# One iteration order for another on all engines of an attention and expert kernel

### What is the reference?

```python
xn = layernorm(x)                                   # (2, 512, 256)
# attention branch, 16 heads of 128
q, k, v = [silu(conv4(xn @ W)) for W in (Wq, Wk, Wv)]
g = -exp(A_log) * softplus(xn @ Wfa @ Wfb + dt_bias)
beta = sigmoid(xn @ Wb)
q, k = l2norm(q) * 128**-0.5, l2norm(k)
for t in range(T):                                  # per head, S is 128 x 128
    S = S * exp(g[t])[:, None]
    u = (v[t] - k[t] @ S) * beta[t]
    S = S + outer(k[t], u)
    o[t] = q[t] @ S
s = (rmsnorm(o, o_norm_w) * sigmoid(xn @ Wga @ Wgb)) @ Wo
# expert branch, 64 experts of inner size 64, top 8
w = top8_softmax(xn @ gate_w.T)
f = sum_e w[:, e] * (silu(xn @ gate_e) * (xn @ up_e)) @ down_e
f = f + sigmoid(xn @ sh_gate1.T) * shared_expert(xn)
out = x + s * silu(f)
```

### Which lines change?

The same steps with the same waits run in other lists, and in other iterations, on SyncE (all loads), TensorE, VectorE, ScalarE and GpSimd. No step's own code is changed. ScalarE's list has both SiLU steps of a cycle (`silu_kq` and `silu_v`) behind one another, with the expert SiLU beside them; before, `silu_v` stood behind `gate_exp`. The side steps stand in iterations 0 to 8 instead of 0 to 3. The 16 expert units are no longer at one fixed place of a cycle: each half of a unit has its own place. Weight loads have their own places too. The diff, with the lists of VectorE, GpSimd and most of SyncE left out:

```diff
-                units(load_projections, i, {0: 1})
-                units(load_gate_up, i, {0: 0})
...
-                once(send_route, i, 1)
...
-                units(load_projections, i, {4: 2, 5: 3, 6: 4, 7: 5, 8: 6, 9: 7, 10: 8, 11: 9, 12: 10, 13: 11, 14: 12, 15: 13, 16: 14, 17: 15})
-                units(load_gate_up, i, {4: 4, 5: 5, 6: 6})
...
+                units(load_projections, i, {3: 1, 6: 2, 8: 4, 14: 7, 25: 15})
+                units(load_down, i, {0: 0, 2: 1, 4: 2, 10: 4, 16: 6, 29: 13})
+                units(load_out, i, {3: 1, 16: 5, 29: 14})
...
+                once(send_route, i, 3)
...
+            for i in range(HEADS + 7):
+                units(expert_gate_up, i, {13: 9}, 0)
+                units(expert_down, i, {21: 15})
+                run(grow, i - 6, 1)
+                units(expert_down, i, {11: 5})
+                units(expert_gate_up, i, {11: 7}, 1)
+                units(expert_gate_up, i, {9: 5}, 0)
+                run(project_v, i - 3, 0)
+                units(expert_gate_up, i, {15: 11, 18: 14}, 1)
+                units(expert_down, i, {18: 11})
+                run(old, i - 6, 2)
+                run(level, i - 5, 5)
+                run(inv_w, i - 5, 3)
+                units(expert_gate_up, i, {4: 0, 14: 10, 18: 14}, 0)
+                run(project_v, i - 3, 1)
+                units(expert_gate_up, i, {5: 1, 8: 4}, 0)
+                units(expert_down, i, {8: 2, 16: 10})
+                units(expert_gate_up, i, {4: 0, 14: 10}, 1)
+                once(betas, i, 3)
+                units(expert_gate_up, i, {17: 13, 19: 15}, 1)
+                once(turn_route, i, 3)
+                units(expert_gate_up, i, {15: 11, 17: 13}, 0)
+                run(solve, i - 6, 2)
+                units(expert_gate_up, i, {6: 2, 9: 5, 13: 9}, 1)
+                units(expert_gate_up, i, {7: 3, 11: 7}, 0)
+                units(expert_down, i, {10: 4, 19: 12})
+                run(inv_t, i - 5, 3)
+                run(level, i - 5, 6)
+                units(expert_down, i, {14: 8})
+                run(grow, i - 6, 2)
+                run(inv_w, i - 5, 4)
+                run(project_k, i - 3, 0)
+                run(old, i - 6, 3)
+                run(inv_t, i - 5, 4)
+                run(norms, i - 4)
+                run(level, i - 4, 0)
+                run(out_project, i - 7)
+                run(solve, i - 6, 3)
+                run(project_k, i - 3, 1)
+                run(inv_w, i - 5, 5)
+                units(expert_down, i, {7: 1})
+                run(read_out, i - 6)
...
+                run(turn_o, i - 6)
+                run(turn_k, i - 5)
+                run(project_q, i - 3)
+                run(solve, i - 5, 0)
+                run(inv_w, i - 4, 1)
+                run(level, i - 4, 3)
+                run(inv_t, i - 4, 1)
+                run(grow, i - 5, 0)
+                units(expert_down, i, {19: 13})
+                run(project_z, i - 3)
+                units(expert_down, i, {9: 3})
+                run(old, i - 5, 1)
+                units(expert_down, i, {6: 0, 12: 6, 15: 9})
+                run(inv_w, i - 4, 2)
+                units(expert_gate_up, i, {6: 3}, 1)
+                units(expert_down, i, {13: 7})
                 once(router, i, 0)
-                once(shared_gate_up, i, 0)
-                once(betas, i, 0)
-                once(clear_sums, i, 0)
-                run(turn_k, i - 5)
-                run(inv_w, i - 4, 1)
-                run(solve, i - 5, 0)
-                run(project_q, i - 3)
-                run(inv_t, i - 4, 1)
-                run(level, i - 4, 2)
-                run(grow, i - 5, 0)
-                run(out_project, i - 6)
-                run(project_z, i - 3)
-                run(old, i - 5, 1)
-                run(level, i - 4, 3)
-                run(inv_w, i - 4, 2)
+                units(expert_gate_up, i, {5: 2}, 0)
...
-                units(expert_gate_up, i, {3: 0, 4: 1, 5: 2, 6: 3, 7: 4, 8: 5, 9: 6, 10: 7, 11: 8, 12: 9, 13: 10, 14: 11, 15: 12, 16: 13, 17: 14, 18: 15}, 0)
...
-                units(expert_down, i, {4: 0, 5: 1, 6: 2, 7: 3, 8: 4, 9: 5, 10: 6, 11: 7, 12: 8, 13: 9, 14: 10, 15: 11, 16: 12, 17: 13, 18: 14, 19: 15})
...
@@ -1339,44 +1380,50 @@
-            for i in range(HEADS + 7):
+            for i in range(HEADS + 12):
+                run(log_n, i - 10)
+                run(quads, i - 11)
+                run(copy_u, i - 12, 3)
+                run(copy_w, i - 11, 5)
+                run(gate_exp, i - 10)
+                run(half_n, i - 10)
+                run(out_square, i - 12)
+                run(copy_x, i - 11)
+                run(out_log, i - 12)
+                run(out_rms, i - 12)
+                run(tap_k, i - 9)
+                run(copy_w, i - 11, 6)
+                run(copy_v, i - 10)
+                run(copy_o, i - 12)
+                run(copy_k, i - 11)
+                run(tap_q, i - 9)
+                run(copy_u, i - 11, 0)
+                run(copy_w, i - 10, 1)
+                run(plus_z, i - 9)
+                run(copy_w, i - 10, 2)
+                run(gate_plus, i - 9)
+                run(copy_u, i - 11, 1)
+                run(exp_e, i - 9)
+                run(silu_kq, i - 9)
+                run(copy_w, i - 10, 3)
+                units(expert_silu, i, {24: 15})
+                run(tap_v, i - 8)
+                run(copy_u, i - 11, 2)
+                units(expert_silu, i, {14: 5, 21: 12})
+                once(route_exp, i, 4)
+                units(expert_silu, i, {11: 2, 15: 6, 19: 10})
+                once(shared_silu, i, 0)
+                once(copy_ga, i, 6)
+                run(square, i - 9)
+                units(expert_silu, i, {18: 9})
+                once(gates, i, 8)
+                units(expert_silu, i, {9: 0, 10: 1, 17: 8, 20: 11, 23: 14})
                 once(copy_fa, i, 0)
-                once(copy_ga, i, 0)
-                once(route_exp, i, 0)
-                run(copy_w, i - 6, 3)
-                run(copy_u, i - 7, 2)
-                run(silu_kq, i - 5)
-                run(square, i - 5)
-                units(expert_silu, i, {5: 0, 6: 1, 7: 2, 8: 3, 9: 4, 10: 5, 11: 6, 12: 7, 13: 8, 14: 9, 15: 10, 16: 11, 17: 12, 18: 13, 19: 14, 20: 15})
-                run(copy_w, i - 6, 4)
-                once(shared_silu, i, 1)
-                once(gates, i, 1)
-                once(copy_route, i, 2)
-                run(log_n, i - 5)
-                run(copy_u, i - 7, 3)
-                run(quads, i - 6)
-                run(half_n, i - 5)
-                run(copy_w, i - 6, 5)
-                run(out_square, i - 7)
-                run(out_log, i - 7)
-                run(out_rms, i - 7)
-                run(copy_x, i - 6)
-                run(tap_k, i - 4)
-                run(copy_w, i - 6, 6)
-                run(copy_v, i - 5)
-                run(copy_o, i - 7)
-                run(gate_exp, i - 5)
-                run(silu_v, i - 4)
-                run(copy_w, i - 5, 1)
-                run(copy_k, i - 6)
-                run(copy_u, i - 6, 0)
-                run(tap_q, i - 4)
-                run(plus_z, i - 4)
-                run(copy_w, i - 5, 2)
-                run(copy_u, i - 6, 1)
-                run(gate_plus, i - 4)
-                run(exp_e, i - 4)
-                run(tap_v, i - 3)
+                units(expert_silu, i, {12: 3, 16: 7})
+                run(silu_v, i - 9)
+                units(expert_silu, i, {13: 4, 22: 13})
+                run(copy_w, i - 10, 4)
+                once(copy_route, i, 8)
             table(SILU)
             ac.wait_ge(end_v, 1)
```

More of the change, by code:

```diff
@@ new lines, in _ @@
+            for i in range(HEADS + 14):
+                units(load_out, i, {1: 0, 14: 3, 23: 9, 28: 12})
+                units(load_projections, i, {3: 1, 6: 2, 8: 4, 14: 7, 25: 15})
+                units(load_down, i, {0: 0, 2: 1, 4: 2, 10: 4, 16: 6, 29: 13})
+                units(load_out, i, {3: 1, 16: 5, 29: 14})
+                units(load_gate_up, i, {4: 3, 8: 5, 9: 6, 15: 9, 22: 12, 23: 13, 24: 15})
+                units(load_route, i, {7: 2, 11: 3, 12: 4, 13: 6, 18: 8, 21: 9, 28: 15})
+                units(load_projections, i, {6: 3, 23: 13})
+                units(load_out, i, {11: 2, 21: 7})
+                units(load_down, i, {13: 5, 23: 11})
+                units(load_out, i, {23: 10})
+                units(load_projections, i, {21: 11})
+                units(load_gate_up, i, {6: 4})
+                units(load_down, i, {21: 7})
+                units(load_route, i, {21: 10})
+                once(send_route, i, 3)
+                units(load_route, i, {4: 0, 6: 1, 12: 5, 14: 7, 25: 12, 26: 13})
+                units(load_out, i, {14: 4, 18: 6, 24: 11, 28: 13})
+                units(load_projections, i, {9: 5, 15: 8, 19: 10, 22: 12})
+                units(load_down, i, {9: 3, 21: 8, 22: 9, 27: 12, 29: 14})
+                units(load_gate_up, i, {1: 0, 2: 1, 11: 7, 12: 8, 17: 10, 19: 11, 23: 14})
```

(164 more changed lines are left out.)

30 lines of the change are left out of this document (removed).

### What did one profiled run look like?

How to read it: one execution, slowest core, us unless ns; L and a number is a source line. 1 busy time by engine, 2 the same in 40 slices (tenths; PEclk the granted TensorE clock), 3 DMA queues, 4 the chain that set the end, 5 groups by cost and what they waited for, 6 DMA issues and landing times.

```text
span 452.4 us, 24021 instructions; the slowest of 8 cores (448.4 to 452.4 us)
## 1 busy us (share of the span) xinstructions
PE 394.2 (87%) x9875; PEld 289.8 (64%) x9875; DVE 324.5 (72%) x1097; ACT 322.1 (71%) x692; POOL 153.4 (34%) x267
## 2 busy tenths in 40 slices
PE   0868899999999989988999999999999999887873
PEld 0624566767676767666776767676767677765641
DVE  2346777878788778787887876887878788775412
ACT  3277868787878868787878787797878787861312
POOL 2004434343443343333434342443443343433000
PEclk9998999999999999999999998999999999998655
DMA  7922131304050403122221304041212000000000
GB/s 209 304 57 92 52 84 51 86 7 141 3 143 5 131 15 109 38 70 77 64 84 45 103 5 141 4 113 35 63 38 62 3 17 4 17 4 14 4 0 12
DMA packets 15484, 28.35 MB, mean 63 GB/s; under 512 B 1680, under 2 KB 9104, under 8 KB 15376
## 3 DMA queue, kind: packets, MB, share of 16 engines
q1 hardware_dynamic: 15376, 26.81, 20.2%
HBM read 26.64 MB, written 0.16 MB: 59 GB/s over the span
## 4 chain that ended last, share of the span: by engine, by line
PE 67%; issue 13%; ACT 10%; DVE 7%; DMA 1%; POOL 1%; ACTq 0%; DVEq 0%; POOLq 0%
PE FB L412 8%; PE FB L624 6%; PE FB L420 5%; PE IA L536 5%; PE CHB L583 5%; PE LV L480 5%; PE ACC L632 3%; ACT L1131 3%; PE IA L512 3%; PE LV L466 3%; PE CHB L593 3%; PE CHB L572 2%; PE IA L526 2%; PE IA L502 2%; PE LV L439 2%
## 5 line engine op out<-in xcount | busy, mean ns | idle before, releaser
L1131 ACT ACT_TABLE_LOAD x84 | 107.8, 1283 | 2.2 <-PEq L1532 0.7
L1414 POOL TENSOR_TENSOR kq<-kq,tot 128x256 f32<-128x256 f32 x96 | 66.5, 693 | 104.7 <-PE LV L480 100.2
L836 DVE TENSOR_TENSOR KpQ<-KpQ,tot 128x320 f32<-128x320 f32 x96 | 59.7, 622 | 3.2 <-PE LV L480 1.7
L769 DVE SCALAR_TENSOR_TENSOR act_v<-FB,wpc,act_v 128x511 f32<-128x511 f32 (+2 forms) x48 | 35.6, 742 | 21.3 <-ACT act_v L1174 21.2
L480 PE MATMUL LV<-KpQ,kq 128*32 128x16 f32 (+1 forms) x2560 | 37.9, 189 | 2.6 <-issue 2.3
L536 PE MATMUL IA<-TP,Ws 32*32 32x16 f32 x2048 | 29.0, 181 | 12.5 <-ACT Ws L1221 12.5
L1399 POOL TENSOR_TENSOR tot<-tot 128x160 f32<-128x160 f32 (+2 forms) x96 | 37.6, 392 | 3.8
L1262 ACT ACTIVATE U<-CHB,scal 128x128 f32<-128x128 f32 x64 | 23.4, 366 | 20.1 <-PE CHB L583 19.9
L412 PE MATMUL FB<-xT,wpc 128*128 128x512 f32 x64 | 37.3, 668 | 0.0
L761 DVE SCALAR_TENSOR_TENSOR kq<-FB,wpc,kq 128x511 f32<-128x511 f32 (+2 forms) x48 | 35.1, 731 | 0.6
L536 PEld LDWEIGHTS IA<-TP,Ws 32*32 32x32 f32 x2048 | 22.6, 108 | 20.0 <-ACT Ws L1221 15.6
(11 more groups left out here) (175 smaller groups left out, 923.1 us busy)
## 6 DMA issues: line engine op xcount, KB each, us to landing
wpc<-wproj SPq DMA_DIRECT2D x16, 518.0 KB, 4.2
gu<-wgu SPq DMA_DIRECT2D x16, 512.0 KB, 3.8
dw<-wdown SPq DMA_DIRECT2D x16, 256.0 KB, 3.3
wo<-wout SPq DMA_DIRECT2D x16, 128.0 KB, 4.1
wbc<-route_rows SPq DMA_DIRECT2D x32, 64.0 KB, 3.1
xw<-x SPq DMA_DIRECT2D x1, 512.0 KB, 6.2
pro<-wab SPq DMA_DIRECT2D x1, 256.0 KB, 6.9
mask<-masks SPq DMA_DIRECT2D x1, 224.0 KB, 9.0
```

The source lines that it names most:

```text
L769: stt(act_v(u)[:, j:SEQ], FB[2][:, 0:SEQ - j], tap_of(u, 2, TAPS - 1 - j), act_v(u)[:, j:SEQ], ALU.mult, ALU.add).then_inc(done[f"conv_v{j ...
L836: tt(q, q, by.to_broadcast([P, (EXT - lo) // (2 * s), s]), ALU.mult).then_inc(done[f"queries{l}"], 1)
L1131: ac.preload_act_table_set(name)
L1414: tt(k, k, by.to_broadcast([P, hi // (2 * s), s]), ALU.mult).then_inc(done[f"keys{l}"], 1)
```

### What were the times without the change?

| | before |
|---|---|
| median of 3 runs | 455.59 us |
| the profiled execution's own time | 454.21 us |
| its span (slowest core) | 452.4 us |
| TensorE busy with matmuls | 394.2 us, 87% of the span |
| VectorE busy | 324.5 us, 72% |
| ScalarE busy | 322.1 us, 71% |
| GpSimd busy | 153.4 us, 34% |
| ScalarE table loads | 84, 107.8 us in all |
| chain that ended last | TensorE 67%, issue 13%, ScalarE 10%, VectorE 7% |

### What was predicted before the run?

The prediction took TensorE to bound the kernel, with 394 us of matmuls unchanged. Its terms summed as 455.6 - 5 (wait for the copy) - 2 (prologue) - 1 (end) = 447.6 us, range 440 to 456 us.

### What happened to the run time?

The kernel now needs 3.9% less time.

The changed kernel took 436.66 us in the median of 3 runs (436.33 to 438.05), against 455.59 us before. The ratio is 0.9605, with a 95% interval of 0.9564 to 0.9646: 4% faster, 18.9 us.

The account below looks back on a forecast made before the run.

Parts of the forecast that it names:

- TensorE bounds the kernel: Steady cycle of about 24.5 us: TensorE matmuls busy 22.65 us, ScalarE 19.11 us and VectorE 19.22 us of work.
- The table loads taken away are off the path: ScalarE: one load of 1.28 us fewer in each of 16 cycles, about 20 us, nearly all off the path.
- TensorE's one wait, 11.2 us for the level 1 copy on ScalarE, is half regained because the copy stands clear of the load and the SiLU of v: Inverse step: TensorE's 14 waits for the copy of Ws, 11.2 us in all; about half, 5 us, counted as gained.
- the term of 5 us: Gain counted from TensorE's wait for the copy of Ws in the inverse: about half of 11.2 us.
- The fear behind the halving: ScalarE's level 4 copy, now behind the square and the SiLU of v, may give some of the gain back.
- What the waits list leaves out counts for nothing: In the steady cycles the sum counted only the wait for the copy of Ws, with no term for other gaps.
- The side steps in the prologue give 2 us: Prologue: TensorE idle for 9.0 us; side steps spread over the first projections give back 2 us.
- The end gives 1 us: End: TensorE idle for 5.07 of 20 us at clock 0.59; the last head's recurrence is a chain; 1 us gained.
- The way to the slower side: expert units in uneven places leave some cycles without cover: Inverse steps: 0.8 us of new wait in each of 16 cycles, giving 463 us; chance of slower 0.19.

### Why was the prediction wrong?

The forecast was 447.6 us with a range of 440 to 456 us. The kernel came to 436.66 us, faster as forecast and 3.3 us below the range.

The main cause of the gain: with the new lists of all engines TensorE no longer waits in each cycle for the copy on ScalarE that level 1 of the triangular inverse needs, and no wait of that size comes in its place. "Cycle" is here the time from the softplus step of one head to that of the next, and all figures are of the median core unless said otherwise. The 13 cycles from head 2 to head 15 take 299.9 us instead of 315.1 us. TensorE's gaps in them fell from 18.3 to 7.5 us. The wait of 0.84 us for the level 1 copy, 10.9 us over 13 cycles, is gone, and so are about 3.3 us of stops inside groups of matmuls, while 3.4 us of waits for VectorE came in, each at most 0.5 us, ahead of the turning of the output.

Two kinds of runs show it. With one needless table load put right ahead of that copy in each cycle of the changed kernel the wait was back (17.2 us in 14 times) and the kernel took 459.58 us, so the whole gain was gone. And it takes the fit of the lists, not ScalarE's alone: with ScalarE's list alone put back the changed kernel took 543.06 us, and with ScalarE's new list alone (its expert SiLU at one fixed place) the kernel before took 546.88 us. Moving the one SiLU that stood in the way brought nothing (454.91 against 454.31 us) or a loss (477.47 us). Which of the lists of TensorE, VectorE, GpSimd and SyncE have to go with it was not tested one by one.

Point by point:

- **TensorE bounds the kernel.** Right. It was busy for 94% of the 13 cycles before and is for 97% now. The forecast took 22.65 of 24.5 us, 92%, from one of the least busy stretches of that length.
- **The table loads taken away are off the path.** Right. ScalarE's busy time fell by 18.4 us, and a kernel with 69 loads instead of 84, by the move of one SiLU and with all else in its old place, took 454.91 us beside 454.31 us. Where a load stands does matter: one load more in each cycle, right ahead of the level 1 copy, cost the changed kernel 21.6 us; the cycle itself grew by 1.21 of the 1.28 us, and a lower clock did the rest. The Trainium skill, "ScalarE: Activation LUTs", section "What ACT_TABLE_LOAD costs", gives about 1283 ns for a load, which this trace has, and about 1380 ns of drain beside it. Here the next step starts 0.01 us behind a load, so the measured 1.28 us is what counts.
- **TensorE's one wait, 11.2 us for the level 1 copy on ScalarE, is half regained because the copy stands clear of the load and the SiLU of v.** This is the step that failed, in size and in part of its reason. All of the wait was regained, and the term of 5 us measured 15.2 us over the 13 cycles, of which about 1.5 us is work that moved behind head 15. The fear behind the halving was that the level 4 copy would give time back. It was well founded for the old lists: with the SiLU of v moved ahead of that copy alone, the wait moved to exactly it, about 1 us a cycle. In the changed kernel ScalarE is free 0.99 us before that copy's input comes, and TensorE has a key projection and a recurrence step between the two level 4 steps, which keep it busy for 0.9 us beyond the copy's end; the old list had only the norms there. I had read each engine's list by itself, and a copy's slack is a property of all lists together.
- **What the waits list leaves out counts for nothing.** This term is missing from the sum without a reason. Of the 18.3 us without a matmul in the 13 cycles the one wait was 10.9 us. Of the other 7.4 us, 3.3 us of stops went, but 3.4 us of waits for VectorE came in. Besides this the matmuls themselves covered 4.4 us less, 1.5 us of it the work that moved.
- **The side steps in the prologue give 2 us.** The mechanism was right, the size too small. Everything ahead of head 2 gained 4.2 us, and with the side steps put back at the head of the lists the kernel lost 4.4 us. The spread is narrower than passes 0 to 8 make it look: on TensorE they stand in passes 0 to 4, and ScalarE's new loop numbers the same work five passes higher.
- **The end gives 1 us.** It gave 3.8 us from head 15 on, with about 1.5 us more work in it. The gaps between matmuls there fell from 12.3 to 10.0 us. No run took this part by itself, so which moves did it stays open.
- **The way to the slower side: expert units in uneven places leave some cycles without cover.** This was misread. The end of one pass of the loop and the top of the next adjoin, so each cycle holds both gate and up halves of one unit, and only the down steps, 1.0 us each, fall unevenly. At their shortest, cycles with none of them take 22.0 to 22.5 us, with one 22.9 to 23.4 us, with two 23.7 to 23.8 us; before, each cycle had one and took 23.8 us. A cycle that lacks one is shorter by the missing work and does not wait.
- **Not foreseen: the cores lie further apart.** In the profiled executions they lay within 4.0 us and now lie within 15.6 us, and the slowest sets the time: the median core gained 23.3 us and the slowest 16.1 us. This pair makes the spread look larger than it is. In 35 other executions of the kernel before the slowest core stood 1.2 to 6.5 us over the median core, 3.8 us in the median of them; in the three of the changed kernel it was 8.5, 8.0 and 3.2 us. So without the spread, which the sum had left out, the kernel would have been still further below the range.

What stays open: the smallest set of moves that has the gain. Two moves on TensorE and ScalarE got 0.8% (451.49 us); the changed kernel got 4%.

### What carries over to other kernels?

When engines run fixed lists against each other, don't price a move by the wait that it removes. Look for the step that will wait next, and for what the other engine has to run there: the same SiLU, moved alone or with one step of TensorE, handed a wait of 0.6 to 1 us from level 1 to level 4, to the read-out and to level 5. The wait can come through a third engine: with the old list on ScalarE alone, a late SiLU held up VectorE, and VectorE held up TensorE for 2.2 us a cycle. Take lists from a tuned set together or not at all; one list out of its set cost 92 to 106 us here. And hold a waits list against the whole gap time of several cycles: its largest line held 10.9 of 18.3 us here, and a single stretch of 24.5 us would have made it 0.84 of 1.85.

### What did the runs show of the hardware?

**The clock fell in kernels that never idled long.** With the SiLU of v ahead of the level 4 copy TensorE had no gap over 1.31 us between heads 2 and 15, and yet its granted clock was 0.50, the lower of the two levels (1.2 GHz), for 32.4 us of that stretch on the median core. In the stretch before such a fall it was busy for 25.77 of 28 us. With ScalarE's new list alone, and gaps up to 1.45 us, it was at half for 90.5 us. With the SiLU behind the copy, gaps of up to 1.31 us too, it was not on the median core, and neither was it on the slowest core of the changed kernel, with gaps of up to 1.67 us. So one wait's length does not tell the two apart, and what does is open. The Trainium skill, "TensorE: Matmul & The Clock Gate", section "What's actually happening", says "the default state is throttled, and activity releases the throttle"; the traces agree so far as the two kernels with the most gap time in that stretch (53.8 and 46.6 us, the two swaps of ScalarE's list) lost the most clock, and differ where the SiLU ahead of the copy, with 17.4 us of gaps, lost 32.4 us and the kernel before, with 18.3 us, lost none. The falling clock is the larger part of why a single move that only shifted a wait could cost 19 us (ratio 1.0407).

**Stops inside a group of matmuls.** On its slowest core the changed kernel stood still for 1.5 to 1.7 us three times in the middle of an inverse step, each time in a group of matmuls of one source line, where nothing is waited for. One of them, TensorE's timeline:

```profile
68.88 0.42 PE L514 MATMUL IA<-Tr,Bs 32*32 32x16 f32 x27
70.88 0.24 PE L514 MATMUL IA<-Tr,Bs 32*32 32x16 f32 x5 [1.58 <-issue]
```

Such stops (over 0.3 us, same line before and behind) sum to 5.7 us between heads 2 and 15 on that core and 0.3 us on the median core, and that core took 305.6 us for the stretch against 299.9 us: the same 5.7 us. In the kernel before the median core had 3.6 us of them, more evenly spread.

The traces tie them to the loading of instructions. The profile has a queue of kind "instruction", q8, which brings 80 blocks of 16 KB to each core. All ten traces together hold 227 stops of over 0.3 us, and in every one of them TensorE went on 1.1 to 1.7 us after such a block had landed. If stops and blocks were unrelated, about one in eight would, as the blocks come 4.5 to 6.0 us apart in the median of a core. They also fall into steps of many small matmuls: the norms, the levels, the inverse. That the blocks came too late for TensorE is the plain reading; no run changed their timing, so it stays argued. Why some kernels have hardly any (2 in all in the one with the key projection moved up) is open.
